# Squared attention: weights folded beside the second expert layer, second chunk's norm inside the feature projection's block

## The chip, the cores and the metric

The kernel runs as one program on the 8 NeuronCores of one Trainium2 chip. The cores don't communicate; each computes its share. The time is the device time of the slowest core, in microseconds (us). Each core has TensorE (PE, matmul; its weight loads are shown as PEld), VectorE (DVE), ScalarE (ACT), GpSimd (POOL) and SyncE (SP). They run their own instruction streams and wait for each other through semaphores.

## The reference, cut to what matters

Six sublayers on x of 2 x 1024 tokens of 256 features: expert layer, softmax attention, expert layer again, ternary FFN, squared attention, ternary FFN. The one that the change touches:

```python
def _L1_attn_ref(hidden_states, Wq, Wk, Wv, Wo, gamma, beta):   # T tokens, 16 heads of 16
    q = (hidden_states @ Wq.T).reshape(b, t, H, D)
    k = (hidden_states @ Wk.T).reshape(b, t, H, D)
    v = (hidden_states @ Wv.T).reshape(b, t, H, D)
    q = _layer_norm(q * gamma + beta)      # over the 16 features of a head
    k = _layer_norm(k * gamma + beta)
    q = q * D ** (-0.5)
    attn = jnp.einsum('bqhd,bkhd->bhqk', q, k) ** 2
    attn = jnp.where(mask, attn, 0.0)      # causal
    o = jnp.einsum('bhqk,bkhd->bqhd', attn, v)
    o = o / (sum of attn + EPS)
    return o.reshape(b, t, H * D) @ Wo.T

x = x + 0.5 * _L0_ffn_ref(_layernorm(x), ...)   # second expert layer
x = x + 0.5 * _L1_ffn_ref(_layernorm(x), ...)   # ternary FFN
x = x + _L1_attn_ref(_layernorm(x), ...)        # squared attention
x = x + 0.5 * _L1_ffn_ref(_layernorm(x), ...)   # ternary FFN
```

## The kernel before

Each core holds one batch element of 1024 tokens, as 8 tiles of 128 tokens in two chunks of 512 (CH), and answers for two of the tiles. A layer is a `k.layer()` that holds one or more blocks; in a block every engine gets a hand-written list of instructions, and a block ends for all engines together, with a barrier. Behind each layer stands one more small block, in which SP clears the layer's semaphores.

**Expert layer** (`experts`). It walks over 26 hidden steps (13 column blocks of 128 for each of two chunks; `JC` is 13) and 5 + 2 further steps for the lag. In step s, PE does `up(s)` (eight matmuls of 512 columns into two banks), `down(s - 7)` (eight of 256) and one `combine(s - 5)`; ACT does the silu and a high part; DVE the product, a low part and the hidden value; in step 19 DVE also adds the sums of the first chunk to x (`add_sums`, L717), for which PE's `down` of step 20 waits. Work of other layers is hung into these steps with a `Beside` table: `beside.add(engine, s, step)` puts a function behind engine's work of step s. In the second expert layer the table holds the ternary quantization of `w_proj` (PE, DVE, ACT, POOL in steps 9 to 16, then POOL's scaling of the weights in step 18), and from step 22 the norm of the first chunk for the FFN. All of them use the one free bank, `PS[:, 5, :]`.

**Norm.** For a chunk n: `stats` (seven small DVE instructions), `rstd` (one on POOL), `normalize` (four DVE instructions, L438), and for each half d of the features `turn` (four PE transposes, L452) and `high` (an ACT copy to `x_turned`, L457). In the ternary FFN ahead of squared attention the norm of chunk 0 is done beside the steps. The norm of chunk 1 can begin only when that layer has ended.

**Feature projection** (`feature_project`). q and k are normalized by head over 16 features of x W gamma + beta. The subtraction of the mean and gamma are folded into the weights: `centre_gamma` = centre * gamma, then `wqk_t` = wqk times centre_gamma (four 128-column products for each half d, fp32), and `beta_t` = centre times beta. Before, the first block does this fold, the norm of chunk 1, and POOL's memsets of `v_aug` (to 1) and of two tiles of `q_stack` (to 0). The second block does for chunk n = 0, 1: feature matmuls of the groups m (`BLOCKS`: 2, 3, 0, 1 for chunk 0, where groups 0 and 1 are queries and 256 columns wide; 2, 3 for chunk 1), L1904; evacuation by ACT as y and as its square, L1946 and L1947; group sums of the squares on PE, L1913; square root on ACT, L1949; reciprocal on DVE, L1969; the value matmuls on PE, L1924, and their copy into `v_aug` by ACT, L1953; the spread of the reciprocals to the features on PE, L1933; and the product with y, in two fp16 parts. PE runs the value matmuls beside the square root and the reciprocal. An fp32 matmul appears as two records in the trace. A third block copies q and k into `q_stack` and `k_stack`, and then the attention follows.

Of the kernel before, what the change touches and what calls it, by code (L numbers as in the profile page):

```python
# [7 lines left out]
P = 128  # L8
# [1801 lines left out]
def feature_project(k, PS, L, XT, norm, QX, KT, VA, spare):  # L1810
# [14 lines left out]
    with ExitStack() as ctx:  # L1825
        Wqk, Wv, gam, bet, CB, GS, SP, epsq, CP, seen = (L[name] for name in (
            "wqk1", "wv1", "gamma", "beta", "centre", "group_sum", "group_spread", "eps", "copies", "seen"))
        CG = k.sb(ctx, "centre_gamma", [P, P], F32)
        WT = k.sb(ctx, "wqk_t", [P, KD, 4, P], F32)
        BT = k.sb(ctx, "beta_t", [P, 1], F32)  # L1830
        centred = k.sem("centred")
        folded = k.sem("folded")
        fold_copied = k.sem("fold_copied")
# [7 lines left out]
        with nc.Block() as block:  # L1841

            @block.gpsimd
            def _(pool):
                norm.rstd(pool, NCH - 1)
                pool.wait_ge(norm.xn_ready, TPC * NCH)
                pool.memset(VA[:, :, :, :], 1.0).then_inc(ones_set, 1)
                pool.memset(QX[:, :, 0, :], 0.0)
                pool.memset(QX[:, :, 4, :], 0.0).then_inc(q_zeroed, 1)

            @block.vector
            def _(dve):
                norm.stats(dve, NCH - 1)
                dve.wait_ge(k.late_loaded, 16 * k.n_late)
                dve.tensor_scalar(CG[:, :], CB[:, :], gam[:, 0:1], None, ALU.mult).then_inc(centred, 1)
                norm.normalize(dve, NCH - 1)
                dve.wait_ge(folded, 3)
                for d in range(KD):
                    dve.tensor_copy(WT[:, d, :, :].rearrange("p m n -> p (m n)"), PS[:, d, :]).then_inc(fold_copied, 1)
                dve.tensor_copy(BT[:, :], PS[:, 2, 0:1]).then_inc(fold_copied, 1)  # L1860

            @block.tensor
            def _(pe):
                pe.wait_ge(centred, 1)
                for d in range(KD):
                    for a in range(2):
                        for o in range(KD):
                            mm = pe.matmul(PS[:, d, (2 * a + o) * P:(2 * a + o + 1) * P], Wqk[:, a, o, d * P:(d + 1) * P],
                                           CG[:, :], start=True, stop=True)
                    mm.then_inc(folded, 1)  # L1870
                pe.matmul(PS[:, 2, 0:1], CB[:, :], bet[:, :], start=True, stop=True).then_inc(folded, 1)
                for d in range(KD):
                    norm.turn(pe, NCH - 1, d)

            @block.scalar
            def _(act):
                for d in range(KD):
                    norm.high(act, NCH - 1, d)

# [12 lines left out]
        VAR, SPREAD, V = 4, (5, 6), (7, 6)  # L1892
        with nc.Block() as block:

            @block.tensor
            def _(pe):
                pe.wait_ge(fold_copied, 3)
                for n, blocks in enumerate(BLOCKS):
                    for m in blocks:
                        if n:  # L1900
                            pe.wait_ge(sq_ready, place[n - 1, m] + 1)
# [13 lines left out]
                    mm.then_inc(var_psum, 1)  # L1915
                    for i in range(2):
# [18 lines left out]

            @block.scalar
            def _(act):
                act.wait_ge(ones_set, 1)
                for n, blocks in enumerate(BLOCKS):
                    for m in blocks:  # L1940
                        w = width(m)
# [513 lines left out]
```

## Time and profile before

| | |
|---|---|
| time, median of 3 runs | 666.33 us (665.09 to 666.43) |
| profiled execution, its own time | 664.98 us |
| its span, slowest core (6) | 663.0 us |
| spans of the eight cores | 659.4 to 663.0 us |
| mean granted TensorE clock, cores 0 to 7 | 0.937, 0.939, 0.947, 0.941, 0.949, 0.928, 0.928, 0.928 |

The span runs from the first to the last instruction of a core; the time of an execution also holds what lies around it. All views are of core 6 unless they say otherwise. A granted clock of 1.00 is TensorE's upper level (2.4 GHz), 0.50 its lower one (1.2 GHz). Matmuls are pipelined, so the durations of neighbours overlap; the distance from start to start is the measure.

### The profile page before, as it was taken

What the parts mean: (1) busy time and instruction counts of PE and PEld (TensorE: products, weight loads), DVE (VectorE), ACT (ScalarE), POOL (GpSimd) and SP (SyncE); (2) the same over time, 40 slices, a digit from 0 to 9 for tenths busy, and PEclk for the clock granted to TensorE, in tenths of its full rate; (3) what the DMA queues carried; (4) which work ended last, traced back from release to release, by engine and by line L of the source; (5) the groups of instructions that cost most, each with busy time, mean ns of one, the idle gap of its engine ahead of it and who ended that gap; (6) DMA issues with size and microseconds to landing.
All of it is one profiled execution on the core that took longest, in us unless ns stands there. A gap on an engine that the chain in (4) does not pass through costs nothing. (4 is left out here: it accounts for less than half of the span.)

```text
span 663.0 us, 9513 instructions; the slowest of 8 cores (659.4 to 663.0 us)
## 1 busy us (share of the span) xinstructions
PE 542.3 (82%) x3294; PEld 248.9 (38%) x3310; DVE 443.0 (67%) x934; ACT 369.4 (56%) x564; POOL 195.5 (29%) x207
## 2 busy tenths in 40 slices
PE   0588879778989999999986589889697859899956
PEld 0334445532422222222232335455354535343334
DVE  3479997756669889999831468998676534362234
ACT  0656543336568888888876144533274505377724
POOL 1107775240014532131233000781055540000004
PEclk9699999887979999999999789999899959889979
DMA  8480000000000000000000000000000000000000
GB/s 231 135 261 1 1 0 1 0 25 11 9 1 10 1 2 1 3 0 1 2 1 0 1 1 1 0 1 1 0 1 1 1 1 0 0 17 1 1 1 16
DMA packets 8275, 12.36 MB, mean 19 GB/s; under 512 B 3700, under 2 KB 6324, under 8 KB 7972
## 3 DMA queue, kind: packets, MB, share of 16 engines
q1 hardware_dynamic: 7700, 11.24, 5.6%
q10 hardware_dynamic: 528, 0.52, 0.3%
q8 instruction: 26, 0.43, 0.3%
q14 instruction: 21, 0.17, 0.1%
HBM read 11.43 MB, written 0.26 MB: 18 GB/s over the span
## 5 line engine op out<-in xcount | busy, mean ns | idle before, releaser
L1499 ACT ACTIVATE pt<-banks 128x1024 f32<-128x1024 f32 x128 | 124.2, 1028 | 7.4 <-PE banks L1376 7.4
L1528 DVE TENSOR_REDUCE maxima<-banks 128x1 f32<-128x512 f32 x156 | 100.0, 682 | 12.5 <-PE banks L1363 12.2
L613 PE MATMUL banks<-x_high,w 128*128 128x512 f16 x208 | 81.9, 394 | 5.3 <-DVE moe_s L698 3.5
L613 PE MATMUL banks<-x_low,w 128*128 128x512 f16 x208 | 81.7, 393 | 0.0
L1389 PE MATMUL banks<-pt,v_aug 128*32 128x512 f32 x512 | 69.7, 616 | 9.4 <-POOL pt L1636 7.3
L1363 PE MATMUL banks<-k_stack,q_stack 48*128 48x512 f16 x206 | 67.2, 398 | 5.7 <-DVE o L1558 1.4
L635 PE MATMUL banks<-w,moe_h_halves 128*128 128x256 bf16 x416 | 55.4, 277 | 16.1 <-DVE moe_h_halves L703 13.1
L1376 PE MATMUL banks<-q_stack,k_stack 58*128 58x512 f16 x256 | 65.6, 392 | 0.7 <-ACT pt L1499 0.6
L680 ACT ACTIVATE moe_s<-banks 128x512 f32<-128x512 f32 x52 | 30.7, 595 | 49.7 <-PE banks L613 49.6
L1636 POOL TENSOR_TENSOR pt<-pt,mask_factor 128x512 f32<-128x512 f32 x32 | 40.5, 1265 | 49.0 <-ACT pt L1499 49.0
L635 PEld LDWEIGHTS banks<-w,moe_h_halves 128*128 128x128 f16 x416 | 39.1, 99 | 36.4 <-DVE moe_h_halves L703 22.0
L703 DVE TENSOR_TENSOR moe_h_halves<-moe_h,moe_h_halves 128x512 f16<-128x512 f32 x52 | 51.1, 983 | 1.4 <-ACT moe_h_halves L669 0.8
L669 ACT ACTIVATE moe_h_halves<-moe_h 128x512 f16<-128x512 f32 x52 | 32.6, 627 | 30.4 <-DVE moe_h L711 28.6
L1458 ACT ACTIVATE positive_difference<-banks 128x512 f32<-128x512 f32 x50 | 29.2, 596 | 31.6 <-PE banks L1363 31.4
L698 DVE SCALAR_TENSOR_TENSOR moe_s<-banks,moe_scale,moe_s 128x512 f32<-128x512 f32 x52 | 38.5, 743 | 10.9 <-PE banks L613 6.7
L1363 PEld LDWEIGHTS banks<-k_stack,q_stack 48*128 48x128 f16 x206 | 17.2, 94 | 68.7 <-DVE maxima L1528 25.3
L1525 DVE CUSTOM_DVE_ANT_0 positive_difference<-banks,positive_difference 128x512 f32<-128x512 f32 x50 | 33.7, 684 | 11.5 <-PE banks L1363 11.0
L896 PE MATMUL banks<-x_high,wq_ternary 128*128 128x512 f16 (+1 forms) x96 | 34.0, 365 | 6.5 <-PEq L106 5.3
L711 DVE TENSOR_TENSOR moe_h<-banks,moe_s 128x512 f32<-128x512 f32 x52 | 35.4, 681 | 2.5 <-remote 1.3
L2139 ACT ACTIVATE pt<-banks 128x512 f32<-128x512 f32 x48 | 28.3, 598 | 11.8 <-PE banks L2098 10.8
L896 PE MATMUL banks<-x_low,wq_ternary 128*128 128x512 f16 (+1 forms) x96 | 33.9, 365 | 0.0
L1619 POOL TENSOR_SCALAR max_scaled<-row_maxima 128x8 f32<-128x8 f32 x16 | 3.7, 233 | 100.2 <-DVE row_maxima L1536 99.9
(324 smaller groups left out, 960.0 us busy)
## 6 DMA issues: line engine op xcount, KB each, us to landing
w<-in_w SPq DMA_DIRECT2D x3, 832.0 KB, 9.8
w_gate_up<-in_w_gate_up SPq DMA_DIRECT2D x1, 2048.0 KB, 11.1
q_stack<-max_rows SPq DMA_DIRECT2D x128, 0.5 KB
w_proj<-in_w_proj SPq DMA_DIRECT2D x1, 1024.0 KB, 14.2
x<-in_x SPq DMA_DIRECT2D x1, 512.0 KB, 7.5
x<-in_x ACTq DMA_DIRECT2D x1, 512.0 KB, 8.7
wqk<-in_wqk SPq DMA_DIRECT2D x1, 512.0 KB, 10.6
copies<-in_copies SPq DMA_DIRECT2D x1, 512.0 KB, 5.9
```

The lines of the kernel that those rows point to most:

```text
L613: mm = pe.matmul(PS[:, bank, :], w[:, d, cols], src[:, d, n * CH:(n + 1) * CH], start=(d == 0 and q == 0), stop=(d == 1 and q == 1))
L635: mm = pe.matmul(Y[:, j, :], HP[:, b, part, j * P:(j + 1) * P], W["w2"][:, c, :], start=(c == 0 and part == 0 and j % 2 == 0), stop=(c == ...
L698: dve.scalar_tensor_tensor(out=S[:, b, :], in0=PS[:, 2 + s % 2, :], scalar=hs.scale[:, c:c + 1], in1=S[:, b, :], op0=ALU.mult, op1=ALU.mul ...
L703: dve.tensor_tensor(HP[:, s % 2, 1, :], H[:, s % 2, :], HP[:, s % 2, 0, :], ALU.subtract).then_inc(halves_ready, 1)
L711: dve.tensor_tensor(H[:, s % 2, :], PS[:, 4, :], S[:, s % RING, :], ALU.mult).then_inc(h_ready, 1)
L896: mm = pe.matmul(PS[:, bank, 0:CH], GU[:, d, cols_at(off + c * P, P)], src[:, d, n * CH:(n + 1) * CH], start=(d == 0 and q == 0), stop=(d ...
L1363: pe.matmul(take("max", a), QS[rows, p, j * P:(j + 1) * P], keys, start=True, stop=True).then_inc(a_ready, 1)
L1376: pe.matmul(PS[:, g, :], KS[rows, unit, st * P:(st + 1) * P], QS[rows, p, :], start=True, stop=True).then_inc(score_ready, 1)
L1389: mm = pe.matmul(PO[32 * g:32 * g + 32, :], VA[:, ev % NKV, st, :], PT[:, r % 2, g, :], start=(st == 0), stop=True, skip_group_check=True)
L1499: act.activation(PT[:, r % 2, heads, :], PS[:, heads, :], ACT.Exp).then_inc(exp_done, 1)
L1528: dve.tensor_reduce(M[:, p, cols_at(TPC * e + j, 1), half], PS[:, RING["max", a][0], :], X_AX, ALU.max).then_inc(max_done, 1)
L1636: pool.tensor_tensor(probs, probs, factor[:, :].unsqueeze(1).broadcast_to([P, GRP, P]), ALU.mult).then_inc(masked, 1)
```

## The change

The fold becomes a class `FeatureWeights`, whose steps stand in the `Beside` table of the second expert layer: centre_gamma on DVE in step 18, the two halves of the fold on PE and their copies on ACT in steps 19 and 20, the bias in step 21, all in bank 5. The copies out of PSUM are ACT's instead of DVE's. `centre_gamma`, `wqk_t` and `beta_t` now live in the memory of the whole program. The first block of the feature projection is gone. Its POOL work stands in the block of the feature matmuls; its DVE work stands ahead of DVE's first reciprocal; PE's turns and ACT's copies of chunk 1 stand ahead of the third group of chunk 0, in two banks (5 and 6) instead of one; ACT waits for the memset of `v_aug` only ahead of its first copy into it.

```diff
@@ -1807,7 +1807,56 @@
         attention_out(k, PS, out, TPC, TT, next_norm, 1)
 
 
-def feature_project(k, PS, L, XT, norm, QX, KT, VA, spare):
+class FeatureWeights:
+
+
+    def __init__(self, k, ctx, L, bank):
+        self.k, self.L, self.bank, self.bank_free = k, L, bank, None
+        self.CG = k.sb(ctx, "centre_gamma", [P, P], F32)
+        self.WT = k.sb(ctx, "wqk_t", [P, KD, 4, P], F32)
+        self.BT = k.sb(ctx, "beta_t", [P, 1], F32)
+        self.centred = k.sem("centred")
+        self.folded = k.sem("folded")
+        self.copied = k.sem("fold_copied")
+
+    def centre(self, dve):
+        dve.wait_ge(self.k.late_loaded, 16 * self.k.n_late)
+        dve.tensor_scalar(self.CG[:, :], self.L["centre"][:, :], self.L["gamma"][:, 0:1], None, ALU.mult).then_inc(self.centred, 1)
+
+    def fold(self, pe, d):
+        if d == 0:
+            pe.wait_ge(self.centred, 1)
+            pe.wait_ge(*self.bank_free)
+        else:
+            pe.wait_ge(self.copied, d)
+        for i in range(4):
+            mm = pe.matmul(self.bank[:, i * P:(i + 1) * P], self.L["wqk1"][:, i // 2, i % 2, d * P:(d + 1) * P],
+                           self.CG[:, :], start=True, stop=True)
+        mm.then_inc(self.folded, 1)
+
+    def fold_bias(self, pe):
+        pe.wait_ge(self.copied, KD)
+        pe.matmul(self.bank[:, 0:1], self.L["centre"][:, :], self.L["beta"][:, :], start=True, stop=True).then_inc(self.folded, 1)
+
+    def copy(self, act, d):
+        act.wait_ge(self.folded, d + 1)
+        act.activation(self.WT[:, d, :, :].rearrange("p m n -> p (m n)"), self.bank[:, :], ACT.Copy).then_inc(self.copied, 1)
+
+    def copy_bias(self, act):
+        act.wait_ge(self.folded, KD + 1)
+        act.activation(self.BT[:, :], self.bank[:, 0:1], ACT.Copy).then_inc(self.copied, 1)
+
+    def place(self, beside, s):
+        beside.add("dve", s - 1, self.centre)
+        for d in range(KD):
+            beside.add("pe", s + d, lambda pe, d=d: self.fold(pe, d))
+            beside.add("act", s + d, lambda act, d=d: self.copy(act, d))
+        beside.add("pe", s + KD, self.fold_bias)
+        beside.add("act", s + KD, self.copy_bias)
+        beside.add("pe", s + KD + 1, lambda pe: pe.wait_ge(self.copied, KD + 1))
+
+
+def feature_project(k, PS, L, XT, norm, weights, QX, KT, VA, spare):
 
 
 
@@ -1823,14 +1872,9 @@
         return OC if m < QB else CH
 
     with ExitStack() as ctx:
-        Wqk, Wv, gam, bet, CB, GS, SP, epsq, CP, seen = (L[name] for name in (
-            "wqk1", "wv1", "gamma", "beta", "centre", "group_sum", "group_spread", "eps", "copies", "seen"))
-        CG = k.sb(ctx, "centre_gamma", [P, P], F32)
-        WT = k.sb(ctx, "wqk_t", [P, KD, 4, P], F32)
-        BT = k.sb(ctx, "beta_t", [P, 1], F32)
-        centred = k.sem("centred")
-        folded = k.sem("folded")
-        fold_copied = k.sem("fold_copied")
+        Wv, GS, SP, epsq, CP, seen = (L[name] for name in (
+            "wv1", "group_sum", "group_spread", "eps", "copies", "seen"))
+        WT, BT = weights.WT, weights.BT
         q_zeroed = k.sem("q_zeroed")
         ones_set = k.sem("v_ones_set")
         YF = k.sb(ctx, "y", [P, 4, CH], F32)
@@ -1838,45 +1882,6 @@
         HL = k.sb(ctx, "y_parts", [P, NCH, 4, 2, CH], F16)
         SD = k.sb(ctx, "deviation", [GR, 2, CH], F32)
         RS = spare[0:GR, 0:2 * CH].rearrange("p (a n) -> p a n", a=2)
-        with nc.Block() as block:
-
-            @block.gpsimd
-            def _(pool):
-                norm.rstd(pool, NCH - 1)
-                pool.wait_ge(norm.xn_ready, TPC * NCH)
-                pool.memset(VA[:, :, :, :], 1.0).then_inc(ones_set, 1)
-                pool.memset(QX[:, :, 0, :], 0.0)
-                pool.memset(QX[:, :, 4, :], 0.0).then_inc(q_zeroed, 1)
-
-            @block.vector
-            def _(dve):
-                norm.stats(dve, NCH - 1)
-                dve.wait_ge(k.late_loaded, 16 * k.n_late)
-                dve.tensor_scalar(CG[:, :], CB[:, :], gam[:, 0:1], None, ALU.mult).then_inc(centred, 1)
-                norm.normalize(dve, NCH - 1)
-                dve.wait_ge(folded, 3)
-                for d in range(KD):
-                    dve.tensor_copy(WT[:, d, :, :].rearrange("p m n -> p (m n)"), PS[:, d, :]).then_inc(fold_copied, 1)
-                dve.tensor_copy(BT[:, :], PS[:, 2, 0:1]).then_inc(fold_copied, 1)
-
-            @block.tensor
-            def _(pe):
-                pe.wait_ge(centred, 1)
-                for d in range(KD):
-                    for a in range(2):
-                        for o in range(KD):
-                            mm = pe.matmul(PS[:, d, (2 * a + o) * P:(2 * a + o + 1) * P], Wqk[:, a, o, d * P:(d + 1) * P],
-                                           CG[:, :], start=True, stop=True)
-                    mm.then_inc(folded, 1)
-                pe.matmul(PS[:, 2, 0:1], CB[:, :], bet[:, :], start=True, stop=True).then_inc(folded, 1)
-                for d in range(KD):
-                    norm.turn(pe, NCH - 1, d)
-
-            @block.scalar
-            def _(act):
-                for d in range(KD):
-                    norm.high(act, NCH - 1, d)
-
         y_psum = k.sem("y_psum")
         y_ready = k.sem("y_ready")
         sq_ready = k.sem("sq_ready")
@@ -1890,13 +1895,24 @@
         v_psum = k.sem("v_psum")
         v_done = k.sem("v_done")
         VAR, SPREAD, V = 4, (5, 6), (7, 6)
+        norm.banks = (PS[:, 5, :], PS[:, 6, :])
         with nc.Block() as block:
+
+            @block.gpsimd
+            def _(pool):
+                norm.rstd(pool, NCH - 1)
+                pool.wait_ge(norm.xn_ready, TPC * NCH)
+                pool.memset(VA[:, :, :, :], 1.0).then_inc(ones_set, 1)
+                pool.memset(QX[:, :, 0, :], 0.0)
+                pool.memset(QX[:, :, 4, :], 0.0).then_inc(q_zeroed, 1)
 
             @block.tensor
             def _(pe):
-                pe.wait_ge(fold_copied, 3)
                 for n, blocks in enumerate(BLOCKS):
                     for m in blocks:
+                        if n == 0 and m == blocks[2]:
+                            for d in range(KD):
+                                norm.turn(pe, NCH - 1, d)
                         if n:
                             pe.wait_ge(sq_ready, place[n - 1, m] + 1)
                         w = width(m)
@@ -1913,6 +1929,8 @@
                         mm = pe.matmul(PS[0:GR, VAR, 0:w], GS[:, m, :], SQ[:, m, 0:w], start=(m == blocks[0]),
                                        stop=(m == blocks[-1]), skip_group_check=True)
                     mm.then_inc(var_psum, 1)
+                    if n == 0:
+                        norm.wait(pe, NCH - 1)
                     for i in range(2):
                         if n:
                             pe.wait_ge(v_done, 2 * (n - 1) + i + 1)
@@ -1935,9 +1953,11 @@
 
             @block.scalar
             def _(act):
-                act.wait_ge(ones_set, 1)
                 for n, blocks in enumerate(BLOCKS):
                     for m in blocks:
+                        if n == 0 and m == blocks[2]:
+                            for d in range(KD):
+                                norm.high(act, NCH - 1, d)
                         w = width(m)
                         act.wait_ge(y_psum, place[n, m] + 1)
                         if n:
@@ -1947,6 +1967,8 @@
                         act.activation(SQ[:, m, 0:w], PS[:, m, 0:w], ACT.Square, bias=BT[:, 0:1]).then_inc(sq_ready, 1)
                     act.wait_ge(var_psum, n + 1)
                     act.activation(SD[:, n % 2, :], PS[0:GR, VAR, :], ACT.Sqrt, bias=epsq[:, 0:1]).then_inc(sd_ready, 1)
+                    if n == 0:
+                        act.wait_ge(ones_set, 1)
                     for i in range(2):
                         act.wait_ge(v_psum, 2 * n + i + 1)
                         st = TPC * n + 2 * i
@@ -1964,6 +1986,8 @@
                     dve.tensor_tensor(HL[:, n, m, 1, 0:w], YF[:, m, 0:w], HL[:, n, m, 0, 0:w],
                                       ALU.subtract).then_inc(lo_ready, 1)
 
+                norm.stats(dve, NCH - 1)
+                norm.normalize(dve, NCH - 1)
                 for n, blocks in enumerate(BLOCKS):
                     dve.wait_ge(sd_ready, n + 1)
                     dve.reciprocal(RS[:, n % 2, :], SD[:, n % 2, :]).then_inc(rs_ready, 1)
@@ -2175,13 +2199,13 @@
                 normalize(NKV - 1)
 
 
-def squared_layer(k, X, PS, C, L, dram, XT, norm, next_norm, spare):
+def squared_layer(k, X, PS, C, L, dram, XT, norm, next_norm, weights, spare):
 
     with ExitStack() as ctx:
         QX = k.sb(ctx, "q_stack", [P, NH, 8, P], F16)
         KT = k.sb(ctx, "k_stack", [P, NH // 2, TOK], F16)
         VA = k.sb(ctx, "v_aug", [P, ST, NH, 2 * HD], F32)
-        feature_project(k, PS, L, XT, norm, QX, KT, VA, spare)
+        feature_project(k, PS, L, XT, norm, weights, QX, KT, VA, spare)
         with ExitStack() as inner:
             O = k.sb(inner, "o", [P, OWN, NKV, GRP, HD], F32)
             out = AttentionOut(k, inner, X, C, O, next_norm.stat_done)
@@ -2282,6 +2306,7 @@
         for_moe = Norm(k, "ln_moe", X, C, FREE, XH, XL, share=for_ffn)
         for_own = Norm(k, "ln_own", X, C, FREE, XH, XL, tpc=OWN, share=for_softmax)
         rope = RopeWeights(k, L, C, FREE, XT[:, :, CH:CH + D + KVD])
+        feature_weights = FeatureWeights(k, k.stack, L, FREE)
         gate_parts = k.sb(k.stack, "gate_parts", [P, KD, PARTS, E], BF16)
         with ExitStack() as proj_stack:
             raw_proj = k.sb(proj_stack, "w_proj", [P, Ternary.PROJ, CH], F32)
@@ -2302,6 +2327,8 @@
             beside = Beside()
             proj = Ternary(k, proj_stack, FREE, C, raw_proj, k.raw_loaded, WQ[:, Ternary.GATE_UP:, :])
             place_hidden_scale(beside, fs, squares, WQ, C, FREE, proj)
+            feature_weights.bank_free = (proj.scale_ready, Ternary.PROJ)
+            feature_weights.place(beside, LEAD + JC + 1)
             for_ffn.place(beside, 0, LEAD + JC + 4)
             with k.layer():
                 moe_layer(k, X, PS, C, W, XH, XL, for_ffn, beside)
@@ -2311,7 +2338,7 @@
         with k.layer():
             ternary_ffn(k, X, PS, XH, XL, WQ, C, fs, for_ffn, for_squared.stat_done, beside, None, NCH, CH)
         with k.layer():
-            squared_layer(k, X, PS, C, L, dram, XT, for_squared, for_own,
+            squared_layer(k, X, PS, C, L, dram, XT, for_squared, for_own, feature_weights,
                           W["w1"][:, :, :].rearrange("p d n -> p (d n)").bitcast(F32))
         with k.layer():
             ternary_ffn(k, X, PS, XH, XL, WQ, C, fs, for_own, None, Beside(), out, 1, OC)
```

## Rows read from the trace of the kernel before

**Rows 1.** The page: span, busy share of each engine, granted clock in 40 slices.

```profile
span 663.0 us, 9513 instructions; the slowest of 8 cores (659.4 to 663.0 us)
...
PE 542.3 (82%) x3294; PEld 248.9 (38%) x3310; DVE 443.0 (67%) x934; ACT 369.4 (56%) x564; POOL 195.5 (29%) x207
...
PEclk9699999887979999999999789999899959889979
```

**Rows 2.** Timeline of core 6: start us, us, engine, line, operation; in brackets idle before.

```profile
531.74 1.40 DVE L159 BATCH_NORM_STATS2 token_stats<-x 128x6 f32<-128x256 f32 x4
...
533.91 0.17 DVE L415 TENSOR_TENSOR ln_squared_w<-token_stats 128x4 f32<-128x4 f32 x1 [0.77 <-PEq L106]
...
534.69 0.28 DVE L1855 TENSOR_SCALAR centre_gamma<-centre,gamma 128x128 f32<-128x128 f32 x1
...
535.02 3.78 PE L1868 MATMUL banks<-centre_gamma,wqk 128*128 128x128 f32 x16 [6.30 <-DVE centre_gamma L1855]
...
535.89 1.38 DVE L438 TENSOR_SCALAR ln_squared_xn<-x,ln_squared_w,ln_squared_w 128x256 f32<-128x256 f32 x4 [0.93 <-POOL ln_squared_w L428]
...
537.33 3.51 POOL L1847 MEMSET v_aug<- 128x4096 f32 x1 [1.48 <-DVE ln_squared_xn L438]
...
540.76 1.09 PE L452 MATMUL banks<-identf,ln_squared_xn 128*128 128x128 f32 x4 [0.78 <-ACT x_turned L457]
540.78 1.80 POOL L1848 MEMSET q_stack<- 128x2048 f16 x1
...
542.52 1.80 POOL L1849 MEMSET q_stack<- 128x2048 f16 x1
...
544.68 6.86 PE L1904 MATMUL banks<-x_turned,wqk_t 128*128 128x512 f32 x16 [2.83 <-PEq L1841]
```

**Rows 3.** The same timeline, feature matmuls, square root, value copy, chunk 1.

```profile
548.79 0.19 PEld L1904 LDWEIGHTS banks<-x_turned,wqk_t 128*128 128x128 f32 x1 [0.24 <-issue]
549.22 0.19 PEld L1904 LDWEIGHTS banks<-x_turned,wqk_t 128*128 128x128 f32 x1 [0.24 <-issue]
...
554.27 0.68 ACT L1949 ACTIVATE deviation<-banks,eps 32x512 f32<-32x512 f32 x1 [0.40 <-PE banks L1913]
...
556.19 0.60 ACT L1953 ACTIVATE v_aug<-banks 128x512 f32<-128x512 f32 x1 [1.25 <-PE banks L1924]
...
562.18 6.63 PE L1904 MATMUL banks<-x_turned,wqk_t 128*128 128x512 f32 x8
```

**Rows 4.** Timeline of PE in the second expert layer: one turn and what follows.

```profile
462.17 0.60 PE L452 MATMUL banks<-identf,ln_ffn_xn 128*128 128x128 f32 x4
462.61 0.38 PE L623 MATMUL banks<-cwt,sel 128*128 128x512 bf16 x1
```

**Rows 5.** Windows of core 6: length, busy (instructions) of PE, PEld, DVE, ACT, POOL, clock.

```profile
445.00:459.40 14.40, 14.35 (x88) 8.52 (x88) 12.95 (x31) 5.58 (x10) 5.66 (x6) 1.00 0.00 1
...
534.00:541.00 7.00, 5.20 (x24) 4.83 (x25) 3.63 (x15) 0.60 (x1) 4.68 (x3) 0.50 0.00 1
541.00:544.60 3.60, 0.84 (x4) 0.44 (x3) 0.00 (x0) 0.60 (x1) 3.33 (x2) 0.50 0.00 0
544.60:547.40 2.80, 2.72 (x4) 1.21 (x5) 0.00 (x0) 0.00 (x0) 0.00 (x0) 0.50 0.02 6
547.40:562.00 14.60, 14.02 (x46) 7.48 (x44) 5.64 (x6) 8.40 (x14) 0.00 (x0) 0.97 0.00 0
562.00:568.00 6.00, 6.00 (x8) 2.52 (x8) 1.71 (x5) 2.10 (x4) 0.00 (x0) 0.50 0.00 0
```

**Rows 6.** Timeline of core 6: the value matmuls of chunk 0.

```profile
554.16 3.72 PE L1924 MATMUL banks<-wv,x_turned 128*128 128x256 f32 x16
```

**Rows 7.** Timeline of PE in the second expert layer, step 20.

```profile
444.30 1.12 PE L635 MATMUL banks<-w,moe_h_halves 128*128 128x256 bf16 x8 [0.48 <-DVE x L717]
445.26 0.38 PE L623 MATMUL banks<-cwt,sel 128*128 128x512 bf16 x1
```

**Rows 8.** A normalize tile, duration ns min/median/max; timeline of its slow group.

```profile
L438 DVE TENSOR_SCALAR ln_ffn_xn<-x,ln_ffn_w,ln_ffn_w x8: 399/403/1361, 457.8 to 485.7; 128x256 f32<-128x256 f32 x8
...
483.60 1.42 POOL L967 TENSOR_TENSOR ff_ss<-ff_ss,ff_sq 128x512 f32<-128x512 f32 x1
...
483.81 2.33 DVE L438 TENSOR_SCALAR ln_ffn_xn<-x,ln_ffn_w,ln_ffn_w 128x256 f32<-128x256 f32 x4
```

**Rows 9.** Timeline of core 0, same execution: chunk 1's feature matmuls.

```profile
560.63 5.18 PE L1904 MATMUL banks<-x_turned,wqk_t 128*128 128x512 f32 x8
```

## Prediction

> **What bounds the kernel now.** I read the page first, for the span and the busy shares, then the timeline of the last third, where the line numbers of the changed functions lie, then the windows with the granted clock, and last the timeline of the second expert layer, which receives work. The profiled execution took 664.98 us; its slowest core (6) spans 663.0 us and has PE busy for 82% of it, no other engine over 67% [rows 1]. No engine owns the span, so each stage must be read by itself.
>
> The stretch to see is the first block of the feature projection on core 6 [rows 2]. The FFN layer ends with DVE's token statistics at 533.14. The block opens at 533.91. DVE makes the second chunk's statistics and centre_gamma (0.28 us), waits 0.93 us for POOL's root and normalizes until 537.27; PE folds the weights beside it and turns the chunk. None of this ends the block. POOL does: it waits for the normalized chunk (1.48 us), then clears v_aug (3.51 us) and the two query tiles (1.80 us each) in a row, until 544.32. PE's last turn was over at 541.85; it stands still for 2.83 us until the barrier lets it start the feature matmuls at 544.68. So 10.8 us pass between the two openings, and what they hold for the feature matmuls of chunk 0 is little: those need the folded weights and chunk 0 turned, and chunk 0 was turned inside the FFN layer.
>
> **The change, part by part.**
>
> *One barrier and POOL's memsets leave PE's path.* After the change PE enters the merged block with folded weights and starts on chunk 0 at once. The first DVE instruction of the block stood 0.77 us behind the last of the layer before; PE's own first instruction has no reason to be later, so I take 533.94. Gain: 544.68 − 533.94 = 10.74 us. The memsets still end at about 544.3, as they hang on the same normalize. The first ACT copy into v_aug, which now waits for the 3.51 us memset (over at 540.84), stood at 556.19 [rows 3] and will stand about 9 us earlier, near 547: over 6 us of cover. The query memsets are needed only in the next block. Without that cover POOL would give back what it hid, and no more.
>
> *Chunk 1's norm is inserted in PE's row of feature matmuls,* behind the first two of four groups. The chunk is normalized at 537.27 as before. Two groups of 512 columns are eight records; their weight loads follow each other at 0.43 us at full clock [rows 3], so PE is there at 537.4 at the earliest, at the lower clock near 540.8. No wait. Each turn then takes PE 0.44 us at full clock: the turn in the expert layer starts at 462.17 and the next matmul at 462.61 [rows 4]. Two of them: +0.88 us, at half clock +1.76 us.
>
> *TensorE's clock.* In the old block and in the gap the granted clock was 0.50, the 1.2 GHz level. When the feature matmuls began it stayed there for 2.8 us, then rose; from 547.4 to 562 it was 0.97. At 562 it fell, and all of chunk 1's eight records ran at 0.50 until 568 [rows 5]. Chunk 0's sixteen records, eight of 0.43 and eight of half that, would be 5.15 us at full clock and took 6.86 [rows 2, 3]. In the merged block PE arrives after 5 us of almost no work, so it starts at 1.2 GHz again. The rows show rises after 2.8 us and only after about 6 us of work. The first costs 1.4 us, as now; the second half of 6 us, 3.0. The middle is 2.2: +0.7 us over now. The ends: −1.7 (no slow part) and, with chunk 0 and both turns wholly at the low level, (5.15 + 0.88) less the 1.7 lost now = +4.3 us, of which 0.88 is the second end of the line on the turns.
>
> *ACT's order.* Its two copies of the turned chunk (0.60 us each) now stand between the evacuations of the second and third group, ahead of the square root. That root started 0.40 us behind its releaser PE [rows 3], so ACT had a little slack, and PE's turns delay the later groups by 0.88 us of the 1.2 us. I take +0.3 us; ends 0 and +1.2.
>
> *The fold moves into the second expert layer.* It issues one DVE tensor_scalar at step 18, eight fp32 matmuls of 128 columns (sixteen records) on PE in steps 19 and 20, one bias matmul in step 21, and three ACT copies; no DMA. From 445 to 459.4 PE is busy for 14.35 of 14.40 us at clock 1.00 [rows 5]: here PE is the bound and every PE microsecond counts. The sixteen records took 3.78 us at clock 0.50 [rows 2], so 1.9 us at 1.00 (a check from the other side: sixteen fp32 records of 256 columns took 3.72 us at full clock, half of it is 1.86 [rows 6]). The bias adds 0.2. One hole takes some: in step 20 PE waited 0.48 us for the residual that DVE adds [rows 7]. Price: 1.9 + 0.2 − 0.48 = +1.6 us. The three ACT copies have room: ACT is busy for 5.6 of 14.4 us there [rows 5]. One of them stands ahead of the next silu and waits for PE's fold; but that silu's matmuls come behind the same fold on PE. Only without ACT's room would the 0.6 us count.
>
> DVE's tensor_scalar of 0.28 us comes just before that residual. PE arrives there 0.45 us later than before, so 0.28 hides. But POOL works beside it, scaling weights, and one normalize instruction of the same kind took 1.361 us beside POOL work where the median is 0.403 [rows 8]. If centre_gamma is held up as long, 0.28 + 0.96 = 1.24 us, PE waits for it: 1.24 + 0.93 + 0.2 = +2.4 us for the move. I keep 1.6 and this end. The Trainium skill ("SBUF — State Buffer", the Terms) says that VectorE and GpSimd take their shared pair of ports as a lock for the whole instruction and the loser blocks fully; this speaks against putting such an instruction beside a working POOL, and by it the move would cost the 2.4 us just given, or the sum 0.8 us more. The row of 1.361 us agrees with it.
>
> **Sum.** −10.74 + 0.88 + 0.7 + 0.3 + 1.6 = −7.3 us. Against the profiled execution's 664.98: 657.7. That execution is 1.35 us below the median of the runs (666.33), so the median should come to 659.0.
>
> What lies behind (chunk 1, copies, attention) moves earlier unchanged, save for the clock. Chunk 1's eight records took 6.63 us on core 6, but 5.18 us on core 0 in the same execution [rows 3, 9]. A shift of 7 us can turn this either way: −1.45 for the slowest core, or a like loss elsewhere. I take 0 and keep ±1.45 for the range.
>
> **Rivals.**
> (a) *More is gained.* The clock rises as early as now and chunk 1 gets core 0's speed: −10.74 + 0.88 + 0 + 0 + 1.6 − 1.45 = −9.7, time 656.6. For it: three fewer idle microseconds on PE ahead of the work. Against: the slowest of eight cores sets the time, and one unlucky core is enough. 13% for anything under 657.7.
> (b) *The expert layer pays more.* Fold, copy and silu stand in one ring over PE, ACT and DVE; with the held tensor_scalar (2.4), the full ACT term (1.2) and the clock rising only after 6 us (+1.6, and 0.88 more for the turns): −10.74 + 1.76 + 1.6 + 1.2 + 2.4 = −3.8, time 662.5. For it: DVE is nearly full where centre_gamma goes. Against: each end must come at once. 19% for 660.8 to 664.9.
> (c) *The other side, slower:* the clock does not rise until chunk 0 is through. PE then runs the feature matmuls and turns at 1.2 GHz (6.0 us of slow cost where I count 2.2, so 3.8 more) and behind them the work that is now busy for some 9.9 of the 14.02 us until 562 (4.1 of those are still feature matmuls) [rows 5], of which about 0.5 is covered by a wait: 3.8 + 9.4 = 13.2 us more, time 672.2. It decides from 7.3 us on, that is from 14.6 us more at the low level. For it: the clock did stay low for six busy microseconds behind 562. Against: it rose by 568, and in 2.8 us before. 4%. The Trainium skill ("TensorE: Matmul & The Clock Gate", Part 1) has it that the throttled state is the default and sustained activity releases it; by that a gapless start should rise soon, which is the forecast's 659.0 and not 672.2.
> (d) *The change does not bring PE forward:* something else holds the merged block's start, for instance the fold's results coming late. They are made over 80 us before their use. The time would be 666.33 + 1.6 = 667.9 at worst, 666.3 where the expert layer hides the move. 4%.
>
> **How the numbers follow.** Forecast's own case, 657.7 to 660.8: 60%. With (a) 13, (b) 19, (c) 4, (d) 4. The range 656.0 to 662.8 takes in the forecast, nearly all of (a) and the nearer two thirds of (b), some 85%; its ends are the sums of (a) and (b), rounded outwards. A difference of under 0.2% (1.3 us) can't be told from none here. Faster: forecast, (a) and (b), 0.92; same: most of (d), 0.03; slower: (c) and the rest of (d), 0.05.
>
> **What would show it.** PE's first feature matmul within 1 us behind the last statistics of the FFN layer, with no barrier between; POOL's memsets under PE's matmuls; the turns behind the fourth feature record pair, without a wait for the normalized chunk; the square root about 9 us earlier, counted from the layer's start; the expert layer 1.6 us longer, with the fold's records in steps 19 and 20 at clock 1.00. Wrong would be: PE waiting for the norm or ACT for the memset, a clock of 0.50 through the group sums, or an expert layer over 2.5 us longer.

## The result and the profile after

| | before | changed |
|---|---|---|
| time, median of 4 runs | 665.71 us | 656.20 us (656.02 to 657.37) |
| ratio of the runs, 95% interval | 1 | 0.9861 (0.9843 to 0.9880) |
| span of the slowest core in the profile | 663.0 us | 654.5 us (cores 647.2 to 654.5) |

The change makes the kernel 9.3 us faster (interval 8.0 to 10.5); 7.3 were forecast. The measured 656.2 us lies inside the range, 0.2 us above its lower end of 656.0, and in the stretch under 657.7 that the prediction gave to rival (a) with 13%. Medians are over all runs, ratios over those in which neither die ran at a lower clock than the other and over 1% longer. The page of the changed kernel, to set beside [rows 1]:

```profile
span 654.5 us, 9520 instructions; the slowest of 8 cores (647.2 to 654.5 us)
...
PE 538.2 (82%) x3310; PEld 248.3 (38%) x3310; DVE 442.6 (68%) x931; ACT 370.2 (57%) x567; POOL 194.9 (30%) x207
...
PEclk9699999789979999999999679999989989899979
```

The busy shares have hardly moved: 8.5 us of span are gone, DVE's work is what it was, and PE's busy time fell by 4.1 us. Such a page doesn't show where the time came from. The timeline of the merged block does (core 6; start us, us, engine, line), against [rows 2, 3]:

```profile
532.37 1.40 DVE L159 BATCH_NORM_STATS2 token_stats<-x 128x6 f32<-128x256 f32 x4
...
534.54 0.17 DVE L415 TENSOR_TENSOR ln_squared_w<-token_stats 128x4 f32<-128x4 f32 x1 [0.77 <-PEq L106]
534.54 6.73 PE L1920 MATMUL banks<-x_turned,wqk_t 128*128 128x512 f32 x8 [5.20 <-PEq L106]
...
536.52 1.38 DVE L438 TENSOR_SCALAR ln_squared_xn<-x,ln_squared_w,ln_squared_w 128x256 f32<-128x256 f32 x4 [1.12 <-POOL ln_squared_w L428]
...
537.96 3.52 POOL L1905 MEMSET v_aug<- 128x4096 f32 x1 [1.48 <-DVE ln_squared_xn L438]
...
541.11 1.04 PE L452 MATMUL banks<-identf,ln_squared_xn 128*128 128x128 f32 x8
...
541.98 1.89 PE L1920 MATMUL banks<-x_turned,wqk_t 128*128 128x256 f32 x8
...
543.16 1.80 POOL L1907 MEMSET q_stack<- 128x2048 f16 x1
...
543.80 2.77 PE L1929 MATMUL banks<-y_sq,group_sum 128*32 128x512 f32 x8
...
546.61 0.68 ACT L1969 ACTIVATE deviation<-banks,eps 32x512 f32<-32x512 f32 x1 [0.30 <-PE banks L1929]
...
548.60 0.60 ACT L1975 ACTIVATE v_aug<-banks 128x512 f32<-128x512 f32 x1 [1.31 <-PE banks L1942]
...
554.10 5.40 PE L1920 MATMUL banks<-x_turned,wqk_t 128*128 128x512 f32 x8
```

PE opens the block together with DVE, 2.17 us behind the start of the last statistics; before it was 12.94 us (531.74 to 544.68). POOL's three memsets lie under PE's matmuls and end at 544.96, and the first copy into v_aug at 548.60 waits for PE, not for them. The two turns take 0.87 us (541.11 to 541.98) and no wait stands ahead of them. The windows give the clock (columns as in [rows 5]):

```profile
441.00:450.00 9.00, 9.00 (x61) 6.06 (x60) 7.90 (x15) 3.99 (x9) 7.91 (x9) 1.00 0.00 0
535.00:541.00 6.00, 6.00 (x8) 2.21 (x8) 1.75 (x8) 1.27 (x2) 4.04 (x2) 0.53 0.01 4
541.00:554.00 13.00, 12.42 (x49) 7.21 (x47) 5.30 (x5) 8.04 (x14) 3.96 (x3) 1.00 0.00 0
554.00:558.00 4.00, 4.00 (x6) 1.65 (x6) 2.05 (x6) 1.21 (x4) 0.00 (x0) 0.57 0.00 0
```

From 535 to 541 the clock is at its lower level with PE busy all the time; the rise came 6 us behind the first matmul, not 2.8 as before. In the expert layer PE shows the fold (timeline of PE, steps 19 to 21), all of it at clock 1.00 (the window from 441 to 450), and DVE its centre_gamma (duration in ns min/median/max):

```profile
441.27 1.14 PE L1833 MATMUL banks<-centre_gamma,wqk 128*128 128x128 f32 x8
...
443.96 1.04 PE L635 MATMUL banks<-w,moe_h_halves 128*128 128x256 bf16 x8
...
445.05 1.05 PE L1833 MATMUL banks<-centre_gamma,wqk 128*128 128x128 f32 x8
...
448.76 0.28 PE L1839 MATMUL banks<-beta,centre 128*128 128x1 f32 x2
```

```profile
L1824 DVE TENSOR_SCALAR centre_gamma<-centre,gamma x1: 574/574/574, 440.6 to 440.6; 128x128 f32<-128x128 f32 x1
```

The wait of 0.48 us ahead of step 20's down projection [rows 7] is gone: the fold filled it. centre_gamma took 0.57 us instead of 0.28 [rows 2], beside POOL's work, and nobody waited for the difference.

The same boundaries, read from the timelines of all eight cores of each kernel, give a table by stage. Each number is the distance in us between the starts of two instructions, median of the cores; where the cores fall into two groups, both are given, the larger group first. E: expert layer, product of step 17 to product of step 25. F: last statistics of the FFN layer to first feature matmul. G: from there to the first group sum of chunk 0. H: first spread of chunk 0 to first group sum of chunk 1. K: first copy of q to first score. T: first score to the core's last instruction.

| kernel | E | F | G | H | K | T |
|---|---|---|---|---|---|---|
| before | 22.98 | 12.94 | 6.8 / 7.04 | 10.36 / 8.67 | 12.5 / 11.7 | 70.8 / 72.6 |
| changed | 24.25 | 2.18 | 9.13 | 8.71 | 11.54 / 12.18 | 70.2 / 71.9 |
| e1 fold only | 24.25 | 12.95 | 8.0 | 8.71 | 12.2 | 70.5 |
| e2 merge only | 22.98 | 7.82 | 8.5 / 6.23 | 10.36 | 12.5 | 70.3 |
| e3 memsets only | 22.98 | 11.05 / 9.66 | 7.9 / 6.98 | 8.71 | 12.2 / 11.8 | 70.6 to 73.2 |
| e4 PE kept busy | 24.25 | 2.18 / 2.3 | 6.20 | 8.66 | 11.7 | 72.1 |
| e5 rearranged | 23.53 | 2.18 | 5.33 | 8.71 / 7.02 | 12.2 / 11.6 | 72.1 / 70.2 |
| e6 busy in more places | 23.54 | 2.18 | 5.33 | 7.01 / 10.33 | 12.2 | 70.3 |
| e7 fold twice | 26.03 | 2.18 | 8.04 | 10.17 | 12.35 | 70.3 |

In the changed kernel the second values of K and T belong to core 6 alone, the slowest one. The stretches that are not in the table agree in before and changed to 0.02 us (group sums to spread 6.91, chunk 1's group sums to the copies 11.03), save the FFN layer (58.55 and 58.25 to 58.55). E leaves out what follows step 25, which only e5 and e6 change.

### The profile page after: what moved, and what is told of

Its sections match the earlier page's. It is cut to its first block and busy times, and to the rows that moved or that the text cites. A ratio compares the mean times of both kernels' runs of the same rounds, so it can differ in the third digit from the quotient of the medians.

```text
span 654.5 us, 9520 instructions; the slowest of 8 cores (647.2 to 654.5 us)
## 1 busy us (share of the span) xinstructions
PE 538.2 (82%) x3310; PEld 248.3 (38%) x3310; DVE 442.6 (68%) x931; ACT 370.2 (57%) x567; POOL 194.9 (30%) x207
```

## The experiments

**e1: the fold alone is moved.** The changed kernel, with the norm and the memsets back in a block of their own (POOL's memsets, DVE's statistics and normalize, PE's turns, ACT's copies):

```diff
+        with nc.Block() as block:
+            @block.gpsimd
+            def _(pool):
+                norm.rstd(pool, NCH - 1)
...
+            @block.tensor
+            def _(pe):
+                for d in range(KD):
+                    norm.turn(pe, NCH - 1, d)
...
         with nc.Block() as block:
...
-                        if n == 0 and m == blocks[2]:
-                            for d in range(KD):
-                                norm.turn(pe, NCH - 1, d)
```

> Fold beside the second expert layer as in the changed kernel, but norm of chunk 1 and memsets in a block of their own, as before. Theory (the first block ends when POOL's memsets end, whatever PE and DVE do): from the last token statistics of the FFN layer to the first feature matmul 12.94 us as before; the expert layer pays the same 1.26 us as in the changed kernel; so 1.3 us slower than before. PE has less to do ahead of the feature matmuls, so these may stay at the lower clock longer: up to 1.7 us more. Rival (the fold was part of what held the feature matmuls): that stretch shortens by 1 us or more, and the kernel is not slower than before.

Measured 666.38 us, the same median as the kernel before beside it; ratio 1.0011 (0.9992 to 1.0029), so 0.7 us slower, and not to be told from none. F is 12.95 us, to 0.01 us what it was with the fold in the block. The timeline of core 6 shows who ends it:

```profile
530.99 1.41 DVE L159 BATCH_NORM_STATS2 token_stats<-x 128x6 f32<-128x256 f32 x4
...
541.79 1.80 POOL L1906 MEMSET q_stack<- 128x2048 f16 x1
...
543.94 6.46 PE L1933 MATMUL banks<-x_turned,wqk_t 128*128 128x512 f32 x8 [4.37 <-PEq L1898]
```

The last memset ends at 543.59, PE starts 0.35 us later. The theory holds, the rival falls: taken out of this block the fold frees nothing. It costs its 1.26 us in E. G grew by 1.2 us, H shrank by 1.65 on most cores; with no instruction of them changed, they moved with the granted clock.

**e2: the merge alone.** The changed kernel, with the fold at the head of the merged block and nothing in the expert layer:

```diff
-            feature_weights.place(beside, LEAD + JC + 1)
+                pe.wait_ge(weights.centred, 1)
+                for d in range(KD):
+                    for i in range(4):
+                        mm = pe.matmul(PS[:, FOLD[d], i * P:(i + 1) * P], L["wqk1"][:, i // 2, i % 2, d * P:(d + 1) * P],
+                                       weights.CG[:, :], start=True, stop=True)
+                    mm.then_inc(weights.folded, 1)
...
+                pe.wait_ge(weights.copied, KD + 1)
                 for n, blocks in enumerate(BLOCKS):
```

> One merged block as in the changed kernel, but the fold is done at its head (centre_gamma on DVE, sixteen fp32 matmul records and the bias on PE, three ACT copies) and nothing is added to the expert layer. Theory (entries are set by what PE waits for itself): first feature matmul 2.18 + about 5.9 = 8.1 us behind the last statistics (12.94 before, 2.18 changed); the expert layer is 1.26 us shorter than changed; from the first feature matmul to the first group sum between 7.0 us (clock risen early because PE worked before) and 9.2 us. In all 3 to 5 us faster than before. Rival (merging is all of the gain, the fold's place is worth nothing): within 1 us of the changed kernel.

Measured 662.14 us, ratio 0.9945 (0.9922 to 0.9968): 3.7 us faster than before, and 5.6 slower than the changed kernel by the two ratios. F is 7.82 us (8.1 expected), and G is 8.5 on six cores. On the other two the clock had risen 1.3 us ahead of the first feature matmul, and G is 6.23, below the 7.0 to 9.2 expected. The path is the fold's own, on core 6:

```profile
534.98 3.78 PE L1915 MATMUL banks<-centre_gamma,wqk 128*128 128x128 f32 x16 [6.32 <-DVE centre_gamma L1824]
...
538.80 0.60 ACT L1967 ACTIVATE wqk_t<-banks 128x512 f32<-128x512 f32 x1 [1.11 <-PE banks L1915]
...
539.52 5.96 PE L1929 MATMUL banks<-x_turned,wqk_t 128*128 128x512 f32 x8 [0.53 <-ACT beta_t L1969]
```

So neither part alone comes near the whole: the fold's move alone gives −0.7 us (not to be told from none), the merge alone 3.7, both 9.3. While POOL's tail ended the block, the fold was hidden under it; once the merge removed that cover, the fold would be the wait, and its move pays.

**e3: the memsets alone are moved.** The kernel before, with POOL's memsets in the block of the feature matmuls, first in POOL's list:

```diff
                 norm.rstd(pool, NCH - 1)
-                pool.wait_ge(norm.xn_ready, TPC * NCH)
-                pool.memset(VA[:, :, :, :], 1.0).then_inc(ones_set, 1)
-                pool.memset(QX[:, :, 0, :], 0.0)
-                pool.memset(QX[:, :, 4, :], 0.0).then_inc(q_zeroed, 1)
...
+            @block.gpsimd
+            def _(pool):
+                pool.memset(VA[:, :, :, :], 1.0).then_inc(ones_set, 1)
+                pool.memset(QX[:, :, 0, :], 0.0)
+                pool.memset(QX[:, :, 4, :], 0.0).then_inc(q_zeroed, 1)
```

> The kernel before, with POOL's three memsets moved from the first block into the block of the feature matmuls, nothing else. Theory: the first block then ends with ACT's second copy of the turned chunk, at 542.5 instead of 544.3, so the first feature matmul comes 1.8 us earlier and the kernel is about 1.8 us faster than before, less what the clock takes. Rival (the memsets were the cost, since the page of before shows them last): 7 us faster, as much as they last.

Measured 664.46 us, ratio 0.9983 (0.9962 to 1.0004), so 1.1 us faster, and not to be told from none. F falls by 1.89 us to 11.05 (1.8 expected): behind the memsets stands the chain of fold, turn and ACT copy, 2 us shorter. On two of the eight cores the clock rose during the fold, and F fell to 9.66. G takes back 1 us. The rival's 7 us are excluded by the interval. What the page shows last in a block is worth only its lead over the next engine.

**e4: PE kept busy ahead of the block.** The changed kernel, with matmuls whose result is not used, while PE waits at the end of the FFN layer:

```diff
+                pe.wait_ge(warm.hi_ready, KD)
+                for i in range(19):
+                    pe.matmul(PS[:, 5, :], GU[:, 0, 0:P], XH[:, 0, 0:CH], start=True, stop=True)
```

> The changed kernel, and in addition 19 matmuls of 512 columns into a free bank on PE at the end of the FFN layer, while PE waits for DVE's last additions and statistics; their result is not used. Theory (the clock of the feature matmuls is set by PE's idling ahead of them): granted clock near 1.00 from the first feature matmul on, from there to the first group sum 6.1 to 6.5 us instead of 9.1 to 9.26, so 2.6 to 3.1 us faster than the changed kernel. Rival (the clock falls in the barrier's 0.8 us anyway, or does not depend on such work): 9.1 us as in the changed kernel, same time. If the fillers outlast DVE, the block ends later: loss of up to 0.5 us, to be seen as a longer stretch ahead of the first feature matmul.

Measured 654.29 us, ratio 0.9828 (0.9811 to 0.9845). Timeline and window of core 0:

```profile
530.42 4.26 PE L933 MATMUL banks<-x_high,wq_ternary 128*128 128x512 f16 x19
...
535.76 3.67 PE L1924 MATMUL banks<-x_turned,wqk_t 128*128 128x512 f32 x8 [1.08 <-PEq L106]
```

```profile
534.00:541.00 7.00, 5.92 (x24) 3.27 (x22) 3.16 (x15) 2.79 (x5) 2.82 (x2) 1.00 0.02 4
```

The same eight records that took 6.73 us take 3.67, and G is 6.20 on every core: 2.9 us less, as the theory had it; F grew by 0.1 to 0.15 us on two cores and not at all on six. Yet the time fell by only 1.5 to 2.2 us (against e8, and by the two ratios). T is 72.0 to 72.4 us on all eight cores, where seven of the changed kernel's have 70.2: 1.8 us longer. The place is the output projection of the squared attention, the same eight matmuls, here on core 5 of the changed kernel and core 6 of e4:

```profile
619.92 1.96 PE L1724 MATMUL banks<-wo,o_t 128*128 128x256 f32 x8 [0.35 <-ACT o_t L1714]
```

```profile
620.55 3.65 PE L1728 MATMUL banks<-wo,o_t 128*128 128x256 f32 x8 [0.35 <-ACT o_t L1718]
```

```profile
620.60:624.10 3.50, 3.50 (x8) 2.36 (x8) 0.42 (x1) 0.08 (x1) 0.00 (x0) 0.51 0.00 0
```

On core 6 it ran at the low level (clock 0.51 in the window); on the eight cores it took 3.08 to 3.65 us, where seven cores of the changed kernel needed 1.97 and its slowest, core 6, 3.33. The gain was there, and on the median core 1.8 of its 2.9 us were given back by a stage almost 90 us behind, whose instructions nobody had touched.

**e5: rearranged.** e4, with the fold in steps 24 to 26 (the FFN's norm one step later) and the turns behind the value matmuls, in banks 0 and 1:

```diff
-            feature_weights.place(beside, LEAD + JC + 1)
-            for_ffn.place(beside, 0, LEAD + JC + 4)
+            feature_weights.place(beside, LEAD + JC + 6)
+            for_ffn.place(beside, 0, LEAD + JC + 5)
...
                         mm.then_inc(v_psum, 1)
+                    if n == 0:
+                        for d in range(KD):
+                            norm.turn(pe, NCH - 1, d)
```

> The changed kernel with the PE fillers at the end of the FFN layer, and two of its parts at other places: the fold one step later than PE's hole of 1.6 us allows for (matmuls in steps 24 and 25, bias in 26, the FFN norm one step later), and the two turns of chunk 1 behind the value matmuls, where PE waits 0.5 us for DVE's reciprocal. Theory (a moved PE operation costs its length less the idle of PE at that place): the expert layer pays 0.5 to 0.9 us instead of 1.26; from the first feature matmul to the first group sum 5.3 instead of 6.2 us, and from the group sums to the spread 7.3 instead of 6.9: 0.5 us net. So 1 us less than the kernel with fillers alone. Rival (each costs its whole length wherever it stands): the same time.

Measured 653.07 us, 2.7 us under the changed kernel run again beside it (e8, 655.81) and 1.2 under e4 (1 expected). The turns' part came out: G fell by 0.88 to 5.33, group sums to spread grew by 0.31 to 7.22, 0.57 us net, for the 0.5 us in which PE waited for the reciprocal. The fold's part did not: from step 17 to the end of the expert layer 38.47 us against 37.11 before and 38.38 in the changed kernel, so it costs 1.36 and not 0.5 to 0.9. I had moved the FFN's norm with it, whose normalize makes the hole; which of the two is the reason stays open. On four cores chunk 1 ran faster (H 7.02 instead of 8.71), and on the same four the stretch from the product of step 25 to the last statistics of the FFN layer was as much longer (75.06 us instead of 73.4).

**e6: kept busy in more places.** e5, with such matmuls also at the end of both expert layers (12) and ahead of the turns in both attention output blocks (20 and 16 narrower ones).

> The kernel just described, and fillers on PE at three kinds of places more: 12 matmuls of 512 columns at the end of each expert layer, and 20 and 16 of 256 columns in the output blocks of the two attentions, while PE waits for the norm. Theory (idle PE ahead of a stage makes the stage start at the lower clock, which costs 1.4 to 3 us each time): up to 4 us faster. Rival (at those places the fillers themselves run at the lower clock, outlast the wait, and delay the turns): no gain or a loss of about 1 us; the clock in the output blocks decides it.

Measured 647.74 us against 655.81 of the changed kernel (e8): 8.1 us, 1.2%. Its ratio to the kernel before is 0.9676 (0.9576 to 0.9776), a wide interval because the times of the kernel before, taken beside it, scattered. Against e5 it is 5.3 us faster, more than the 4 expected. By the medians of the cores 1.6 us of it lie ahead of the second expert layer, 2.4 between its step 25 and the last statistics of the FFN layer, 0.9 in H and 1.7 in T, and 0.5 are lost in K. It is the fastest version here. 10 us around the start of the FFN layer that follows the second expert layer, in the changed kernel (e8) and in e6, core 0:

```profile
473.00:483.00 10.00, 6.75 (x27) 2.90 (x28) 5.22 (x17) 3.27 (x6) 0.89 (x1) 0.83 0.00 0
```

```profile
470.00:480.00 10.00, 9.02 (x48) 4.37 (x47) 6.06 (x17) 3.82 (x7) 1.44 (x2) 1.00 0.01 2
```

**e7: the fold twice.** Each fold matmul of the changed kernel issued twice (`for i in (0, 1, 2, 3, 0, 1, 2, 3)`).

> The changed kernel with each of the eight fold matmuls issued twice, so 16 more records in the expert layer's steps 19 and 20. Theory (in these steps PE is the bound; the first 0.8 us of the fold filled holes that are now used up): the layer from the product of step 17 to that of step 25 takes 24.25 + 1.9 = 26.1 us. Rival (the 1.26 us that the move cost come from waits in the ring of PE, ACT and DVE, not from PE's own work): less than 1 us more.

E is 26.03 us on all cores: 1.79 us more for sixteen more records (26.1 was expected), for which PE took 1.78 us (two groups of 2.02 and 1.95 against 1.14 and 1.05). In these steps a PE microsecond is a microsecond of the kernel. The time went to 658.26 us, 2.45 over e8's 655.81; G shrank by 1.1 us and H and K grew by 2.3, with no instruction of them changed.

**e8: the changed kernel again.** 

> The changed kernel once more, on the same chip as the others of this call, as the measure for them: ratio 0.984 to 0.988 to the kernel before.

Measured 655.81 us, 0.980 (0.9716 to 0.9883) of the kernel before, whose own times scattered beside it; the 0.984 to 0.988 expected lie inside the interval. Its stages are those of the changed kernel in the table to 0.03 us, but for one core with K of 12.19 and T of 71.90, as core 6 had in the table.

## Why the prediction was right, point by point

| term | forecast | measured |
|---|---|---|
| entry of the feature matmuls (F) | −10.74 | −10.77 |
| two turns | +0.88 | +0.87 |
| clock over chunk 0 (rest of G) | +0.7 | +1.2 to +1.6 |
| ACT's order | +0.3 | 0 |
| fold in the expert layer (E) | +1.6 | +1.26 |
| chunk 1, copies, attention, last FFN | 0, ±1.45 | −0.8 on core 6, median of cores −3.1 |

On core 6, the slowest in both profiles, the stages of the last 275 us add up to −7.8 us, near the 7.3 forecast; 0.65 us more lies ahead of the second expert layer, where nothing was changed. On the median core the same stages give −10.5 us. The runs' 9.3 us stand between the two.

*Entry.* Right to 0.03 us, and e1, e2 and e3 show each of its parts: POOL's end set the block (e1), the next chain stood 1.9 us ahead of it (e3), and the fold in the merged block would have held the matmuls back by 5.6 us (e2, 7.82 less 2.18).

*Memsets and norm.* Both were covered as forecast. The square root stood 7.66 us earlier on the span's clock with the layer 0.63 later, so 8.3 us by the layer's start; "about 9" was a little high, by the clock.

*Clock of chunk 0.* The step that was mis-sized. The middle between two rises was taken; the late one came on every core, at +1.2 to +1.6 us instead of 0.7 (+1.6 on core 6). Its bound of 3.0 us for a rise after 6 us of work held, and e4 shows that it is PE's idling before the block that costs it: with PE busy, the slow part is gone.

*ACT.* Charged, but not needed: the square root waited for PE again, by 0.30 us (0.40 before).

*Fold.* 2.0 us of PE work, from 0.97, 0.89 and 0.14 us by which its three parts put off the matmul behind them, where 2.1 were forecast. But 0.7 us of it fell into idle PE time, where the forecast counted only the 0.48 us wait shown in [rows 7]. From start to start that hole was larger (core 6 of the kernel before):

```profile
443.44 0.38 PE L613 MATMUL banks<-x_low,w 128*128 128x512 f16 x1
```

The next start is the down projection's at 444.30, 0.86 us on, where the neighbours ahead stand 0.22 apart: a hole of 0.64 us. The down projection itself took 0.96 us up to the next start, 445.26, instead of the usual 0.87. Both together are the 0.7 us. Rival (b)'s held tensor_scalar did occur, at 0.57 us, without a price: DVE then no longer was the one waited for. The Trainium skill's lock rule ("SBUF — State Buffer", Terms) agrees with the longer duration; the 2.4 us worked out beside it did not come.

*What lies behind.* Taken as 0. On core 6 it was −0.8 us, inside the ±1.45: H gave 1.65 and K 0.3, and the output projection, at the low level on this core, took 1.15 back in T. On the median core it was −3.1 us, outside the ±1.45 and the largest error. Chunk 1's eight records took 5.40 us on every core, where before five cores had some 6.6 [rows 3] and three about 5.2 [rows 9]. That is half of rival (a), with a late rise in chunk 0, which (a) had ruled out. e7 and e4 show that this term can't be credited to the change as such: 1.8 us more in a layer ahead turned it back (H 10.17), and e4 moved the slow stretch into the output projection.

The misses partly cancel, and that is luck: on core 6 +0.9 for the clock of chunk 0, −0.3 for ACT, −0.3 for the fold and −0.8 behind, which leaves half a microsecond.

Rival (c), the clock low until chunk 0 is through, fell: it was 1.00 from 541 on. Rival (d) fell with F.

## What to carry to other kernels

Two edits can each be worth little and pay together, when one's cost lies hidden under what the other removes; so price them as a chain: who ends the block now, who would be next, and by how much. Moved work costs its length on the engine that is full at the new place, less the idle time of that engine there. And after a change of a few microseconds compare stage by stage: untouched stages shift by 1 to 2 us each through TensorE's clock, and a gain can be given back far behind.

## What the runs showed of the hardware

With PE idle for the 5.2 us ahead of it, fully busy fp32 matmuls ran at 1.2 GHz for about 6 us before the clock rose, the same on all eight cores (G 9.11 to 9.27). The granted clock had fallen there 0.7 to 1.0 us ahead of the first feature matmul and rose 5.8 to 6.2 us behind it. In e7, where the expert layer further ahead was 1.8 us longer, it fell 3.0 to 3.2 us ahead and rose 3.6 to 3.8 us behind, and G was 1.1 us shorter: the same 5.2 us of idling cost more or less with the moment at which the clock fell. Independent matmuls of 4.3 us in the wait kept 2.4 GHz over the 1.08 us of the barrier, in all eight cores. What sets the moment of the fall and of the rise was not isolated here, nor why all eight cores ran the output projection partly or wholly low in e4, three in the kernel before and one in the changed kernel. A VectorE instruction of 0.28 us took 0.57 us beside GpSimd's tensor work.
